# A twelve-layer decoder kernel on eight cores: block-scaled weights rounded on VectorE and turned as a difference on TensorE, their twelve pieces placed anew

## The chip, the cores and the metric

The kernel runs on all eight cores of one Trainium2 chip. Each core takes one of the eight sequences of the batch and computes it alone; weights are loaded by every core. The metric is the device time of one execution in microseconds, that of the slowest core.

## The reference

For each sequence (128 tokens, width 256) the reference runs twelve stages, each with its normalisation of `x` before it: L0 (linear attention), L0x (cross attention), L0F (gated feed-forward), L1 (causal attention), L1x (cross attention with weights and activations rounded to int8 steps), **L1F (gated feed-forward in block floating point)**, L2 (rotary attention), L2x, L2F (a mixture of low-rank experts), L3, L3x, L3F. The change is about L1F's weights:

```python
def _quantize_elem(x, ebits, mfrac, max_norm):
    ax = jnp.abs(x)
    priv = jnp.floor(jnp.log2(jnp.where(ax == 0, 1.0, ax)))
    priv = jnp.maximum(priv, float(-2 ** (ebits - 1) + 2))
    scale = jnp.exp2(priv - mfrac)
    return jnp.clip(jnp.round(x / scale) * scale, -max_norm, max_norm)

def _quantize_mx(x, ebits, mfrac, emax_elem, max_norm):      # blocks of 32 along the last axis
    amax = jnp.max(jnp.abs(xb), axis=-1, keepdims=True)
    sexp = jnp.floor(jnp.log2(jnp.where(amax == 0, 1.0, amax))) - emax_elem
    ...
    return _quantize_elem(xb / 2**sexp, ebits, mfrac, max_norm) * 2**sexp
# activations: _quantize_mx(x, 2, 3.0, 2.0, 7.5); weights: _quantize_mx(w, 2, 1.0, 2.0, 6.0)
```

L1F is down(q(silu(gate(q(h))) * up(q(h)))), with three weights of 256 x 1024 rounded in this way.

## The kernel before, in words

The program is written out by hand for each engine: a list of calls for TensorE (`tensor_program`), ScalarE, VectorE, GpSimd and SyncE. Every engine runs its list in order. `inc` marks an instruction, `at` names the mark that another engine waits for; `Waits` drops repeated waits. `take(bank, mark)` on TensorE waits until the earlier user of a PSUM bank has been read, and notes what will free it next.

**A stage** looks alike throughout: VectorE normalises (`norm`: statistics L1105, `mean`, `ve` L1109, then GpSimd computes `rstd` L1588, then `h` L1113), TensorE turns `h` (`features`, L287), ScalarE copies it out (`hT`, L892), TensorE multiplies by the weights. Attention goes on with scores, four row maxima on VectorE (`maxima`, L1208), their turn (L501), the maxima subtracted by products with `pick`, exponentials on ScalarE (L957), values, reciprocals (`normalise`, L1215) and the output product (`down`). `warm` fills TensorE's waits with bf16 products of the identity (128x512, L266) whose result nobody reads; the `FILL` tables say how many stand where.

**A weight piece.** The three weights lie in `mxraw` (6144 columns, three loads) and are worked off in twelve pieces of 128x512 (`MXW`: weight n, quarter k). For each weight VectorE takes the maxima of its blocks (`mx_block_maxima`, L1292) and makes from them upper and lower bounds and the least rounding constant (`mx_blocks`, into `mxb`). For each piece VectorE does four operations (`mx_weight`, L1316 to L1323): the exponents of the elements, the clip from above into `u`, the constant `c` for each element (1.5 x 2^22 times its power of two, at least that of the block), the clip from below. GpSimd then adds `c` to `u` (L1593), which rounds, and subtracts it again into the bf16 tile `mxq` (L1595). TensorE turns `mxq` in four bf16 transposes (L677), ScalarE copies the bank into `mgT`, `muT` or `mdT`. There are two pairs of `u` and `c` (`mxw`) and two `mxq`, so piece i waits for piece i-2. The activations of L1F are rounded by `mx` and `mx_out` with the same pairs, VectorE doing both last operations, save for the first half of the inner activation, whose two are on GpSimd.

**The order around them.** The pieces stand between the work of other stages: 0 and 1 before L0F, 2 and 3 after VectorE's norm of L0F, 4 and 5 in L1, 6 to 8 in L1x, 9 and 10 after its output is rounded, 11 in L1F. On GpSimd the pieces lie in one queue with `rstd_of` of every stage. On SyncE the load of `toep` waits for piece 7, because it overwrites `mxraw`; behind it wait `ctxR` and the first third of L3F's weights (`t1`), which need L1's down product.

## Time and profile before

| | us |
|---|---|
| three runs | 277.77, 265.07, 277.58 (median 277.58) |
| the profiled execution | 266.41 |
| its span on the slowest core (core 4) | 264.6 |
| spans of the eight cores | 259.0 to 264.6 |
| busy: PE, PEld, DVE, ACT, POOL | 227.0, 168.9, 158.2, 65.6, 63.8 |

Times in the views are microseconds from the start of the span. PE is TensorE's matmuls, PEld its weight loads (they overlap), DVE is VectorE, ACT ScalarE, POOL GpSimd. Much of PE's busy time is fills (182 of them, 50.5 us), so its share says little; what counts is which engine is late where. Instructions overlap at their ends, so the distance from one start to the next is a better price than the duration of one.

### The profile page before, as it was taken

How to read it: one execution, taken by the hardware profiler on the slowest of the kernel's cores; microseconds unless marked ns; L12 is line 12 of the kernel's file. 1: busy time of each engine (PE TensorE's matmuls, PEld its weight loads, DVE VectorE, ACT ScalarE, POOL GpSimd, SP SyncE). 2: the span in 40 equal slices, each digit the busy share in tenths (PEclk: the TensorE clock that was granted, in tenths of full speed). 3: DMA queues.
4: the chain of work that ended last, by engine and by line, in shares of the span. 5: the costliest groups of instructions: out<-in, count | busy, mean ns of one | idle time of the engine just before them, and what ended most of it. 6: DMA issues, size and time to landing. Idle time of an engine off the chain costs nothing.

```text
span 264.6 us, 4542 instructions; the slowest of 8 cores (259.0 to 264.6 us)
## 1 busy us (share of the span) xinstructions
PE 227.0 (86%) x1923; PEld 168.9 (64%) x1923; DVE 158.2 (60%) x334; ACT 65.6 (25%) x144; POOL 63.8 (24%) x63
## 2 busy tenths in 40 slices
PE   6988999999999978566627979999999999598785
PEld 4863746779766666232213957899999967374374
DVE  2568679665548698965696468222654631944812
ACT  2151515140305224112500132202323011121040
POOL 5010004464311372364332400000035000001500
PEclk9799659999999999896898999999999999869999
DMA  5979999897700004900000000600000000000000
GB/s 112 263 198 331 332 335 348 244 311 313 302 17 2 0 2 97 358 5 0 0 1 2 0 2 0 240 0 2 0 2 1 0 2 0 2 0 0 0 2 20
DMA packets 7738, 25.46 MB, mean 96 GB/s; under 512 B 1811, under 2 KB 5139, under 8 KB 6309
## 3 DMA queue, kind: packets, MB, share of 16 engines
q1 hardware_dynamic: 7718, 25.18, 30.0%
q8 instruction: 15, 0.25, 0.4%
q14 instruction: 5, 0.04, 0.1%
HBM read 25.04 MB, written 0.13 MB: 95 GB/s over the span
## 4 chain that ended last, share of the span: by engine, by line
PE 53%; DVE 21%; issue 14%; POOL 6%; ACT 2%; DMA 2%; SPq 0%; POOLq 0%; DVEq 0%; ACTq 0%
PE bank L266 51%; DVE ng L1208 3%; POOL mxw L1593 2%; DVE ng L1168 2%; DMA w<-in_w 2%; POOL E L1580 2%; POOL mxq L1595 1%; DVE h L1113 1%; DVE mxw L1323 1%; DVE mxw L1320 1%; DVE mxw L1318 1%; POOL rstd L1588 1%; DVE mxb L1292 1%; ACT hT L892 1%; DVE mxs L1259 1%
## 5 line engine op out<-in xcount | busy, mean ns | idle before, releaser
L266 PE MATMUL bank<-identb 128*128 128x512 bf16 x182 | 50.5, 416 | 0.5 <-DVE ng L1208 0.4
L1593 POOL TENSOR_TENSOR mxw<-mxw 128x512 f32<-128x512 f32 x13 | 22.2, 1706 | 68.0 <-DVE mxw L1323 63.8
L266 PEld LDWEIGHTS bank<-identb 128*128 128x128 bf16 x182 | 17.8, 106 | 20.1 <-issue 5.5
L1588 POOL TENSOR_TENSOR rstd<-ve,mhalf 128x1 f32<-128x1 f32 x12 | 6.6, 551 | 93.1 <-DVE ve L1109 93.1
L266 PE MATMUL bank<-hT,w 128*128 128x128 f32 x172 | 22.3, 291 | 3.0 <-ACT hT L892 1.8
L266 PEld LDWEIGHTS bank<-hT,w 128*128 128x128 f32 x172 | 21.2, 204 | 4.3 <-issue 2.4
L266 PE MATMUL bank<-nm,pick 128*128 128x128 f32 (+1 forms) x96 | 16.7, 325 | 3.8 <-DVE nm L1144 3.6
L892 ACT COPY hT<-bank 128x128 f32<-128x128 f32 x22 | 4.8, 269 | 57.7 <-PE bank L287 57.7
L266 PEld LDWEIGHTS bank<-nm,pick 128*128 128x128 f32 x96 | 14.1, 223 | 6.9 <-DVE nm L1144 5.3
L1208 DVE TENSOR_REDUCE ng<-bank 128x4 f32<-128x512 f32 x16 | 9.9, 683 | 10.3 <-PE bank L266 10.3
L1595 POOL TENSOR_TENSOR mxq<-mxw 128x512 bf16<-128x512 f32 x12 | 15.6, 1296 | 0.9
L266 PE MATMUL bank<-w1x,w2f 128*128 128x128 f32 x112 | 12.7, 275 | 0.0
L266 PEld LDWEIGHTS bank<-w1x,w2f 128*128 128x128 f32 x112 | 12.6, 192 | 0.0
L1168 DVE TENSOR_REDUCE ng<-bank 128x2 f32<-128x512 f32 x16 | 9.9, 682 | 3.4 <-PE bank L266 3.4
L266 PEld LDWEIGHTS bank<-mxraw 128*128 128x128 f32 x96 | 11.1, 192 | 0.1
L266 PE MATMUL bank<-mxraw 128*128 128x64 f32 x96 | 11.0, 273 | 0.0
L1653 POOL TENSOR_TENSOR E<-E,w1x 128x512 f32<-128x512 f32 (+1 forms) x4 | 4.5, 1133 | 23.5 <-ACT E L990 23.5
L951 ACT ACTIVATE w2f<-bank 128x512 f32<-128x512 f32 x16 | 8.4, 614 | 6.7 <-PE bank L266 6.7
L1113 DVE TENSOR_SCALAR h<-bank,mv,rstd 128x256 f32<-128x256 f32 x8 | 4.4, 544 | 9.5 <-POOL rstd L1588 9.5
L957 ACT ACTIVATE E<-bank 128x512 f32<-128x512 f32 x16 | 8.6, 601 | 5.2 <-PE bank L266 5.2
L677 PE MATMUL bank<-identb,mxq 128*128 128x128 bf16 x48 | 4.4, 227 | 6.4 <-POOL mxq L1595 6.4
L1215 DVE RECIPROCAL o<-bank 128x128 f32<-128x128 f32 x8 | 7.6, 948 | 3.5 <-PE bank L266 3.5
(257 smaller groups left out, 419.6 us busy)
## 6 DMA issues: line engine op xcount, KB each, us to landing
w2f<-in_w2f SPq DMA_DIRECT2D x1, 4104.0 KB, 19.3
mxraw<-in_mx SPq DMA_DIRECT2D x3, 1024.0 KB, 21.1
w0f<-in_w0f SPq DMA_DIRECT2D x3, 1024.0 KB, 15.9
w<-in_t SPq DMA_DIRECT2D x3, 768.0 KB, 7.2
w<-in_w SPq DMA_DIRECT2D x1, 2048.0 KB, 27.5
w0f<-in_w2f SPq DMA_DIRECT2D x1, 2048.0 KB, 7.1
mxraw<-in_ssm SPq DMA_DIRECT2D x1, 2048.0 KB, 10.7
w<-in_w SPq DMA_DIRECT2D x4, 256.0 KB, 4.8
```

The source lines that it names most:

```text
L266: return e.matmul(out, lhsT, rhs, start=start, stop=stop, skip_group_check=True)
L892: e.copy(hT[:, c, :], psum[4 * c][:, 0:128]).then_inc(*inc("hT", L, c))
L951: e.activation(E0[:, u % 2, hd:hd + 2, :], psum[EXPB[u][r]][:, :].rearrange("p (c t) -> p c t", c=2), ACT.Exp, scale=8 ** -0.5).then_inc(* ...
L957: e.activation(E[:, r * 512:r * 512 + 512], psum[4 + r][:, :], ACT.Exp, scale=0.25).then_inc(*inc("exp", L, r))
L1113: e.tensor_scalar(h[:, :], src, mv[:, 0:1], rstd[:, :], ALU.subtract, ALU.mult).then_inc(*inc("norm", L))
L1168: e.tensor_reduce(ng[:, o_:o_ + 2], psum[MAXB[g][r]][:, :].rearrange("p (c s) -> p c s", c=2), AX, ALU.max, negate=True).then_inc(*inc("ne ...
L1208: e.tensor_reduce(ng[:, 4 * r:4 * r + 4], psum[r][:, :].rearrange("p (c w) -> p c w", c=4), AX, ALU.max, negate=True).then_inc(*inc("negma ...
L1215: e.reciprocal(o[:, a * 128:a * 128 + 128], psum[1 + a][:, 128:256]).then_inc(*inc("rec", L, a))
L1580: e.tensor_tensor(pd[:, s, :, :], y5[:, c, s, :, :], qv[:, s, :].unsqueeze(2).broadcast_to([128, 8, 8, 8]), ALU.mult).then_inc(*inc("pq", ...
L1588: e.tensor_tensor(rstd[:, :], ve[:, :], mhalf[:, :], ALU.pow).then_inc(*inc("rstd", L))
L1593: e.tensor_tensor(u, u, c, ALU.add).then_inc(*inc("mxp", *key))
L1595: e.tensor_tensor(dst, u, c, ALU.subtract).then_inc(*inc("mxo", *key))
```

## The change

- GpSimd has no part in the pieces any more. VectorE, after its four operations, does a fifth (`rounded`): `u` minus `c`, where `c` now is made negative, so `u` holds the rounded value with the constant still in it.
- TensorE takes the constant off while it turns (`turned_difference`): for each of the four 128x128 squares, two f32 products with the identity add up in the bank, `u` turned and the negative `c` turned. The bank is now 512 f32 columns wide.
- There are four pairs: two as before, one in the upper halves of `qT` and `kT`, one in `gated` (used by piece 6 alone). `mxb` is doubled. `MXUC` and `MXWAIT` say which pair a piece uses and whose turning it waits for. `mxq` is gone.
- The first half of L1F's inner activation goes the same way (VectorE adds, TensorE subtracts).
- The pieces, the two q8 weights and the block maxima stand elsewhere in the lists, and fills are fewer: L1 7 to 1, L1x 10 to 1, the maxima fills of L1 and L1x replaced by pieces 3 and 6, the two before the values gone in all stages (`FILL_EXP`), `FILL_DOWN` 7 to 3 and 8 to 1, `l1f` 10 to 6.

```diff
-        mxb = cut(sb("mxb", 192)[:, :], 3)
-        mxw = [sb(f"mxw{n}", 1024) for n in range(2)]
+        mxb = [cut(t, 3) for t in (sb("mxb", 192)[:, :], tables[:, 3648:3840])]
+        mxw = [(t[:, 0:512], t[:, 512:1024]) for t in (sb(f"mxw{n}", 1024) for n in range(2))] + [(qT[:, 512:1024], kT[:, 512:1024])]
...
-        mxq = [sb(f"mxq{n}", 512, BF) for n in range(2)]
         gated = sb("gated", 1024)
+        mxw.append((gated[:, 0:512], gated[:, 512:1024]))
...
+        MXUC = (0, 1, 2, 0, 1, 2, 3, 0, 1, 2, 0, 2)
+        MXWAIT = {3: 0, 4: 1, 5: 2, 7: 3, 8: 4, 9: 5, 10: 7, 11: 9}
+        UC_H, UC_I = 1, (0, 1)
...
-        MXBANK = {1: 1, 2: 1, 3: 2, 5: 5, 6: 1, 9: 5, 10: 6}
+        MXBANK = {1: 1, 2: 1, 3: 1, 5: 5, 6: 1, 8: 6, 9: 5, 10: 6}
...
-        FILL = {"L0x": 4, "L0F": 8, "L1": 7, "L1x": 10, "L2": 7, "L2x": 1, "L2F": 1, "L3": 7, "L3q": 4, "L3x": 7, "L3F": 8}
+        FILL = {"L0x": 4, "L0F": 8, "L1": 1, "L1x": 1, "L2": 7, "L2x": 1, "L2F": 1, "L3": 7, "L3q": 4, "L3x": 7, "L3F": 8}
         FILL_MAXIMA = {"L0x": 4, "L1": 5, "L1x": 4, "L2": 4, "L3": 5}
-        FILL_EXP = 2
-        FILL_DOWN = {"L1": 7, "L1x": 8, "L2": 7, "L3": 7, "L3x": 16}
...
+        PIECE = {"L1": 3, "L1x": 6}
+        FILL_DOWN = {"L1": 3, "L1x": 1, "L2": 7, "L3": 7, "L3x": 16}
...
             def softmax_values(L):
                 bk = take(0, "maxlo", L)
-                warm(bk, FILL_MAXIMA[L])
-                if L == "L1x":
-                    mx_weight(6)
+                if L in PIECE:
+                    mx_weight(PIECE[L])
+                else:
+                    warm(bk, FILL_MAXIMA[L])
                 w.wait_ge(*at("negmax", L, 3))
...
-                if L != "L1x":
+                if L not in PIECE:
                     warm(take(1, *result), 2)
...
-                if L == "L1x":
+                if L in PIECE:
                     take(1, *result)
-                warm(psum[1], FILL_EXP)
...
                 scores("L1", kT)
                 softmax_values("L1")
+                q8_weight(0)
                 down("L1", "l1o", [("oT", "L1", c) for c in range(2)], oT, l1o)
...
                 softmax_values("L1x")
+                q8_weight(1)
                 mx_weight(7)
-                q8_weight(1)
                 bk = take(0, "q8", "o")
-                warm(bk, 4)
                 for a in range(2):
                     w.wait_ge(*at("oT", "L1x", a))
                     i = e.transpose(bk[:, a * 128:a * 128 + 128], oT[:, a, :], ident[:, :])
                 i.then_inc(*inc("otok"))
+                mx_weight(8)
                 out_features("L1x", q8t, ("q8", "o"))
                 w.wait_ge(*at("wqdT", 1))
                 down("L1x", "l1xo", [("oTq", "L1x")] * 2, oT, wpdT)
...
                 i.then_inc(*inc("down", "L0F"))
-                for i in range(2, 4):
-                    mx_weight(i)
-
+                mx_weight(2)
...
+            def turned_difference(bk, uc, places):
+
+                for q, to in enumerate(places):
+                    for k in range(2):
+                        i = mm(bk[:, to:to + 128], uc[k][:, q * 128:q * 128 + 128], ident[:, :],
+                               start=q + k == 0, stop=k == 1)
+                return i
 
             def mx_weight(i):
                 n, k = MXW[i]
                 bk = take(mx_bank(i), "mxT", n, k)
-                w.wait_ge(*at("mxo", "w", n, k))
-                bb = bk[:, 0:256].bitcast(BF)
-                for q in range(4):
-                    to = q % 2 * 256 + q // 2 * 128 if n < 2 else q * 128
-                    i_ = e.transpose(bb[:, to:to + 128], mxq[i % 2][:, q * 128:q * 128 + 128], identb[:, :])
-                i_.then_inc(*inc("mxTz", n, k))
+                w.wait_ge(*at("mxr", "w", n, k))
+                turned_difference(bk, mxw[MXUC[i]], [q % 2 * 256 + q // 2 * 128 if n < 2 else q * 128 for q in range(4)]
+                                  ).then_inc(*inc("mxTz", n, k))
...
             def l1f():
-                for i in range(8, 11):
+                for i in range(9, 11):
                     mx_weight(i)
                 bk = take(0, "hqT")
-                warm(bk, 10)
+                warm(bk, 6)
...
                 for half in range(2):
                     bk = take(5 + half, "gqT", half)
                     warm(bk, 6)
+                    if half == 0:
+                        w.wait_ge(*at("mxr", "i", 0))
+                        turned_difference(bk, mxw[UC_I[0]], [f * 128 for f in range(4)]).then_inc(*inc("gqTz", 0))
+                        continue
                     bb = bk[:, 0:256].bitcast(BF)
-                    w.wait_ge(*at("mxo", "i", half))
+                    w.wait_ge(*at("mxo", "i", 1))
                     for f in range(4):
-                        i = e.transpose(bb[:, f * 128:f * 128 + 128],
-                                        gq[:, half * 512 + f * 128:half * 512 + f * 128 + 128], identb[:, :])
-                    i.then_inc(*inc("gqTz", half))
+                        i = e.transpose(bb[:, f * 128:f * 128 + 128], gq[:, 512 + f * 128:640 + f * 128], identb[:, :])
+                    i.then_inc(*inc("gqTz", 1))
                 bk = residual("L1F", 3)
...
             l1()
             for i in range(4, 6):
                 mx_weight(i)
-            q8_weight(0)
             l1x()
...
-            for i in range(2, 4):
-                mx_weight(i)
+            mx_weight(2)
             hT_copy("L1")
...
-            attend("L1")
+            max_hi("L1")
+            mx_weight(3)
+            exps("L1")
+            q8_weight(0)
             for i in range(4, 6):
                 mx_weight(i)
-            q8_weight(0)
...
             max_hi("L1x")
             mx_weight(6)
             exps("L1x")
-            mx_weight(7)
             q8_weight(1)
+            for i in range(7, 9):
+                mx_weight(i)
             oT_copy("L1x")
-            mx_weight(8)
+            mx_weight(9)
             x_copy("L1x")
-            for i in range(9, 11):
-                mx_weight(i)
+            mx_weight(10)
...
-                e.copy(gqT[:, 4 * half:4 * half + 4, :], cut(psum[5 + half][:, 0:256].bitcast(BF), 4)
-                       ).then_inc(*inc("gqT", half))
+                turned = psum[6][:, 0:256].bitcast(BF) if half else psum[5][:, :]
+                e.copy(gqT[:, 4 * half:4 * half + 4, :], cut(turned, 4)).then_inc(*inc("gqT", half))
...
-                a, hi, lo = (mxb[:, j, :] for j in range(3))
+                a, hi, lo = (mxb[n % 2][:, j, :] for j in range(3))
...
-                e.tensor_scalar(a, a, 0.25 * kc, 0.25 * kc * least, ALU.mult, ALU.max).then_inc(*inc("mxb", n, 4))
+                e.tensor_scalar(a, a, -0.25 * kc, -0.25 * kc * least, ALU.mult, ALU.min).then_inc(*inc("mxb", n, 4))
...
-                if i >= 2:
-                    w.wait_ge(*at("mxo", "w", *MXW[i - 2]))
+                if i in MXWAIT:
+                    w.wait_ge(*at("mxTz", *MXW[MXWAIT[i]]))
+                if i == 2:
+                    w.wait_ge(*at("pv0", 3))
+                if i == 6:
+                    w.wait_ge(*at("down", "L0F"))
...
-                a, hi, lo = (mxb[:, j, 16 * k:16 * k + 16].unsqueeze(2).broadcast_to([128, 16, 32]) for j in range(3))
-                u, c = mxw[i % 2][:, 0:512], mxw[i % 2][:, 512:1024]
+                a, hi, lo = (mxb[n % 2][:, j, 16 * k:16 * k + 16].unsqueeze(2).broadcast_to([128, 16, 32]) for j in range(3))
+                u, c = mxw[MXUC[i]]
...
-                e.scalar_tensor_tensor(out=c3, in0=c3, scalar=kc, in1=a, op0=ALU.mult, op1=ALU.max
+                e.scalar_tensor_tensor(out=c3, in0=c3, scalar=-kc, in1=a, op0=ALU.mult, op1=ALU.min
...
+                rounded(MXUC[i], key)
+
+            def rounded(uc, key):
+
+                u, c = mxw[uc]
+                w.wait_ge(*at("mxu", *key, 3))
+                e.tensor_tensor(u, u, c, ALU.subtract).then_inc(*inc("mxr", *key))
...
             norm("L0F", x[:, :], "x", "L0x")
             for i in range(2, 4):
                 mx_weight(i)
-            for half in range(2):
-                gate(half, ("silu0", half), ("gate0", half, 1), 5 + 2 * half, 512, ("gated0", half))
+            gate(0, ("silu0", 0), ("gate0", 0, 1), 5, 512, ("gated0", 0))
             mx_block_maxima(1, range(4))
             mx_blocks(1)
+            gate(1, ("silu0", 1), ("gate0", 1, 1), 7, 512, ("gated0", 1))
+            mx_weight(4)
             norm_sum("L1")
-            mx_weight(4)
+            for i in range(5, 7):
+                mx_weight(i)
             k_copy("L1", 2)
+            mx_block_maxima(2, range(3))
             maxima("L1")
             max_lo("L1")
             q8_weight(0)
-            mx_weight(5)
+            mx_block_maxima(2, (3,))
+            mx_blocks(2)
             normalise("L1")
             norm_sum("L1x")
             w.wait_ge(*at("norm", "L1x"))
             q8(h[:, :], "q")
-            for i in range(6, 8):
+            for i in range(7, 9):
                 mx_weight(i)
-            mx_block_maxima(2, range(2))
             maxima("L1x")
             max_lo("L1x")
-            mx_block_maxima(2, range(2, 4))
-            mx_blocks(2)
             q8_weight(1)
-            mx_weight(8)
+            mx_weight(9)
             normalise("L1x")
             w.wait_ge(*at("otok"))
             q8(psum[0][:, 0:256], "o")
-            for i in range(9, 11):
-                mx_weight(i)
+            mx_weight(10)
             norm_sum("L1F")
             w.wait_ge(*at("norm", "L1F"))
-            w.wait_ge(*at("mxo", "w", 2, 2))
-            mx(h[:, :], 8, 3, 7.5, ("h",), 0)
-            mx_out(gq[:, 0:256], 0, 8, ("h",))
+            w.wait_ge(*at("mxTz", 2, 0))
+            mx(h[:, :], 8, 3, 7.5, ("h",), 0, UC_H)
+            mx_out(gq[:, 0:256], UC_H, 8, ("h",))
             mx_weight(11)
             for half in range(2):
                 gate(half, ("mxsilu", half), ("mxg", half, 1), 2 + 2 * half, 512, ("inter", half))
                 w.wait_ge(*at("inter", half))
                 if half == 0:
-                    w.wait_ge(*at("mxo", "w", 2, 3))
-                if half == 0:
-                    w.wait_ge(*at("mxo", "w", 2, 3))
-                mx(gated[:, half * 512:half * 512 + 512], 16, 3, 7.5, ("i", half), 1 + half)
-            mx_out(gq[:, 512:1024], 2, 16, ("i", 1))
+                    w.wait_ge(*at("mxTz", 2, 2))
+                    mx(gated[:, 0:512], 16, 3, 7.5, ("i", 0), 1, UC_I[0], -1.0)
+                    rounded(UC_I[0], ("i", 0))
+                    continue
+                mx(gated[:, 512:1024], 16, 3, 7.5, ("i", 1), 2, UC_I[1])
+            mx_out(gq[:, 512:1024], UC_I[1], 16, ("i", 1))
             l2x()
...
-            for i in range(2):
-                mx_weight(i)
-            rstd_of("L0F")
-            for i in range(2, 4):
-                mx_weight(i)
-            rstd_of("L1")
-            for i in range(4, 6):
-                mx_weight(i)
-            rstd_of("L1x")
-            for i in range(6, 11):
-                mx_weight(i)
-            rstd_of("L1F")
-            mx_weight(11)
-            w.wait_ge(*at("hqTz"))
-            mx_out(gq[:, 0:512], 1, 16, ("i", 0))
-            rstd_of("L2")
+            for L in ("L0F", "L1", "L1x", "L1F", "L2"):
+                rstd_of(L)
             w.wait_ge(*at("load", "ctxR"))
-            w.wait_ge(*at("mxo", "w", 2, 3))
+            w.wait_ge(*at("mxu", "w", 2, 3, 3))
...
-            w.wait_ge(*at("mxo", "w", 1, 3))
+            w.wait_ge(*at("mxu", "w", 1, 3, 3))
             load(toep, bass.AP(tensor=IN["ssm"].tensor, offset=0, ap=[[1, 128], [384, 16], [1, 256]]), "toep")
```

## Rows read from the trace of the kernel before

**Rows 1.** the page's chain by engine, and a wait: us in total, times, longest

```profile
PE 53%; DVE 21%; issue 14%; POOL 6%; ACT 2%; DMA 2%; SPq 0%; POOLq 0%; DVEq 0%; ACTq 0%
...
DVE h L1113 <- POOL rstd L1588: 11.6, 11, 4.8
```

**Rows 2.** TensorE's timeline before L0F and L1: start, us, instructions

```profile
52.33 0.61 PE L677 MATMUL bank<-identb,mxq 128*128 128x128 bf16 x8
54.50 0.38 PE L287 MATMUL bank<-ident,h 128*128 128x128 f32 x2
55.39 7.38 PE L266 MATMUL bank<-hT,w0f 128*128 128x128 f32 x64 [0.51 <-ACT hT L892]
...
66.50 0.61 PE L677 MATMUL bank<-identb,mxq 128*128 128x128 bf16 x8
67.59 1.67 PE L266 MATMUL bank<-identb 128*128 128x512 bf16 x7
69.10 0.38 PE L287 MATMUL bank<-ident,h 128*128 128x128 f32 x2
```

**Rows 3.** VectorE's timeline, at L0F, L1x and L1F

```profile
52.55 0.41 DVE L1113 TENSOR_SCALAR h<-x,mv,rstd 128x256 f32<-128x256 f32 x1 [0.67 <-POOL rstd L1588]
...
97.52 2.47 DVE L1208 TENSOR_REDUCE ng<-bank 128x4 f32<-128x512 f32 x4
...
107.51 0.95 DVE L1215 RECIPROCAL o<-bank 128x128 f32<-128x128 f32 x1
...
116.99 0.15 DVE L1109 TENSOR_SCALAR ve<-mv 128x1 f32<-128x1 f32 x1
...
121.96 0.54 DVE L1113 TENSOR_SCALAR h<-bank,mv,rstd 128x256 f32<-128x256 f32 x1 [4.82 <-POOL rstd L1588]
...
136.19 1.24 DVE L1265 TENSOR_SCALAR mxl<-mxs 128x16 f32<-128x16 f32 x1
```

**Rows 4.** GpSimd's timeline, ahead of the norm of L1F

```profile
114.39 3.12 POOL L1593 TENSOR_TENSOR mxw<-mxw 128x512 f32<-128x512 f32 x1 [4.05 <-DVE mxw L1323]
```

**Rows 5.** the page's group of weight loads for the projections

```profile
L266 PEld LDWEIGHTS bank<-hT,w 128*128 128x128 f32 x172 | 21.2, 204 | 4.3 <-issue 2.4
```

**Rows 6.** VectorE's timeline: pieces 2 and 3, block maxima, key copy, L1F

```profile
52.88 0.42 DVE L1316 TENSOR_SCALAR mxw<-mxraw 128x512 int32<-128x512 int32 x1
...
55.02 0.42 DVE L1316 TENSOR_SCALAR mxw<-mxraw 128x512 int32<-128x512 int32 x1
...
63.48 2.46 DVE L1292 TENSOR_REDUCE mxb<-mxraw 128x16 f32<-128x512 f32 x4
...
73.67 0.69 DVE L1203 COPY kT<-bank 128x512 f32<-128x512 f32 x1 [2.78 <-PE bank L266]
...
139.09 0.68 DVE L1275 TENSOR_TENSOR mxw<-mxw,mxl 128x512 f32<-128x512 f32 x1
139.81 0.69 DVE L1281 TENSOR_TENSOR mxw<-mxw 128x512 f32<-128x512 f32 x1
```

**Rows 7.** two stretches: us, busy time of each engine, granted clock, DMA

```profile
55.00:63.00 8.00, 7.61 (x66) 7.62 (x67) 3.04 (x7) 2.72 (x5) 6.90 (x4) 1.00 0.93 313
121.90:127.00 5.10, 4.66 (x14) 1.60 (x12) 4.84 (x15) 1.73 (x5) 0.02 (x1) 0.50 0.00 0
```

**Rows 8.** ScalarE's copies before L1, then TensorE's timeline from L1x to L3

```profile
66.92 1.07 ACT L1001 COPY mxT<-bank 128x512 bf16<-128x512 bf16 x2 [5.30 <-PE bank L677]
...
92.31 0.38 PE L287 MATMUL bank<-ident,q8t 128*128 128x128 f32 x2
...
113.46 0.53 PE L536 MATMUL bank<-ident,q8t 128*128 128x128 f32 x2
...
126.14 0.42 PE L688 MATMUL bank<-identb,gq 128*128 128x128 bf16 x2
...
141.28 0.40 PE L705 MATMUL bank<-identb,gq 128*128 128x128 bf16 x4 [0.79 <-DVE gq L1283]
...
233.41 1.08 PE L266 MATMUL bank<-identb 128*128 128x512 bf16 x2
```

More of the change, by code:

```diff
@@ L1245, in q8, with mx @@
                 round8(q8t[:, 0:256], src, q8s[:, 12:13], q8s[:, 13:14], (key,)).then_inc(*inc("q8", key))
-            def mx(src, nb, mbits, top, key, i):
+            def mx(src, nb, mbits, top, key, i, uc, sign=1.0):
                 kc, least = 1.5 * 2.0 ** (23 - mbits), 2.0 ** -100
@@ L1252, in mx @@
                 hi, lo = (mxl[:, 64 * (i % 2) + 32 * n:64 * (i % 2) + 32 * n + nb] for n in range(2))
-                u, c = mxw[i % 2][:, 0:nb * 32], mxw[i % 2][:, 512:512 + nb * 32]
+                u, c = (t[:, 0:nb * 32] for t in mxw[uc])
                 u3, c3 = (t.rearrange("p (n k) -> p n k", k=32) for t in (u, c))
@@ L1275, in mx, with mx_out @@
                 e.tensor_tensor(u3, u3, wide(lo), ALU.max).then_inc(*inc("mxu", *key, 3))
-            def mx_out(dst, i, nb, key):
-                u, c = mxw[i % 2][:, 0:nb * 32], mxw[i % 2][:, 512:512 + nb * 32]
+            def mx_out(dst, uc, nb, key):
+                u, c = (t[:, 0:nb * 32] for t in mxw[uc])
                 w.wait_ge(*at("mxu", *key, 3))
```

26 lines of the change are left out of this document (8 added, 18 removed).

## The prediction

> **What bounds the kernel now.** I read the chain of waits first. TensorE holds 53% of it, VectorE 21%, GpSimd 6% [rows 1]; the wait table beside it has VectorE waiting 11.6 us for `rstd`, 4.8 of them in one place. Then the timelines around the twelve weight pieces. Before L0F TensorE is the late one: it turns pieces 0 and 1 (0.44 us to its next group), fills, and turns `h` at 54.50 [rows 2], though `h` started at 52.55 and took 0.41 [rows 3]. In L1 it is again TensorE by 0.3 us. In L1x VectorE is late: its maxima start only after pieces 6 and 7, and the reciprocals at 107.51 come straight after piece 8 [rows 3]. At L1F both pass the bound to GpSimd: `ve` is written at 116.99, `h` starts at 121.96 [rows 3], because `rstd` is queued behind pieces 9 and 10, the first addition of which took 3.12 us beside VectorE and ends at 117.5 [rows 4]. From there to L2 VectorE's own roundings rule.
>
> **Prices.** A turned piece was four bf16 transposes (0.61 us for eight, 0.22 a piece by start to start). It becomes eight f32 products of 128x128 with fresh weights, which the trace shows only as projections: 64 records, two for a product, in 7.38 us [rows 2], 0.115 a record, so 16 x 0.115 = 1.85 us. Bounds: below, the old 0.22; above, the weight loads unhidden, 204 ns each on their own line [rows 5], 16 x 0.204 = 3.3 us. I take 1.85: same shape, same change of weights, measured back to back. VectorE's four operations of a piece run 2.14 us from start to start (52.88 to 55.02), and a dependent 128x512 addition adds 0.72 (139.09 to 139.81) [rows 6]: 2.86 a piece. A bf16 fill is 1.51/7 = 0.215 us at full clock [rows 2] and 0.43 at half: the granted clock is 0.50 from 121.9 to 127.0 [rows 7], after TensorE had been mostly idle.
>
> **Sum, in the order of the stages** (offsets against the profiled times; minus is earlier).
> - L0F: pieces 0 and 1 stand in front of the eight fills, which stay. 2 x 1.85 - 0.44 = **+3.25**. Nothing hides it, since TensorE already came 1.5 us after `h`. The added additions on VectorE fit in its idle time ahead of the l0x result. Block maxima of `up` move before the second gate (2.46 us of reductions [rows 6], into an idle gap of 2.9); they and the block scales end some 0.3 us after the gate could start, and the second half of the down product needs that gate only 1.8 us later: nothing.
> - L1 entry: one piece, 1.85, then bank 7 must be copied (0.57, with its release, from the two copies in 1.07 [rows 8]) before its mask seed, 0.22, and one fill, 0.22: 66.50 + 2.9 = 69.5 against 69.10 [rows 2]: **+0.45**. VectorE now does pieces 5 and 6 after `h`, 5.7 us in a gap that held one piece and 2.78 us idle before the key copy at 73.67 [rows 6]; the copy slips by about 0.3 beyond the shift, and the mask seeds cover it. Without those seeds it would be paid.
> - L1 maxima: piece 3 uses bank 1, free only when the second of four maxima is read. Two more take 1.24 (2.47/4 each [rows 3]), the turning 1.85: **+0.6**. Behind it the two fills before the values and four of seven before the down product go (-1.3), the q8 turn (0.6) and the exponentials' later start (0.3) come: **-0.4**. Down product of L1: +0.65 without L0F's part.
> - L1x entry: pieces 4 and 5 cost 3.7 instead of 0.44, the q8 turn has left (-0.5), nine fills have left (-1.95): +0.8, now +1.4 at the query's turn of 92.31 [rows 8]. VectorE is free of pieces 7 and 8 at 92.6 + 5.7 = 98.3, so the maxima start +0.8, and piece 6 in bank 1 adds 0.6 again: +1.4. Then VectorE has q8 (2.4) and one piece (2.86) where it had also two block maxima and the scales (2.0): the reciprocals start at +0.1.
> - L1x exit: eight fills at half clock gave the turn of `q8t` at 113.46 [rows 8]. Piece 8 and one fill take 2.1 from 110.3 at full clock: down product about **-1.25**, and piece 10 ends on VectorE at the same 115.05.
> - L1F norm: no piece is queued on GpSimd. `ve` to `h` was 4.97 us; the other ten norms wait 0.68 each ((11.6 - 4.8)/10 [rows 1]) after a `ve` of 0.15, 0.82 together: **-4.15**. `h` is at -5.4.
> - L1F: the turn of the rounded `h` waits for fills today, then for VectorE alone (3.85 from `h`; TensorE has pieces 9, 10 and six fills done 0.4 us earlier): **-0.3**. From it to the last turn, 126.14 to 141.28 [rows 8], VectorE loses the wait for GpSimd (1.17) and two stalls beside GpSimd's sum, one an operation of 16 columns that took 1.24 [rows 3] (together 1.33), and gains one addition (0.72): **-1.8**. L1F in all: -7.5, and with L0F's +3.25: **-4.25**.
> - L2: the values start earlier by two fills, but VectorE's diagonal work lies in front of the reciprocals: nothing. L3: the two fills of 1.08 us stand between the columns and the values [rows 8]; the exponentials and the clock give back half: **-0.5**.
> - SyncE: the toep load is released when piece 7 is clipped, earlier than now; t1 behind it still waits for L1's down product. Nothing.
>
> The profiled execution took 266.4 us (span 264.6 and 1.8 around it): 266.4 - 4.75 = **262** rounded. Of the three runs shown one took 265.07 and two 277.6 to 277.8, so their median stands 11 us above the execution that I sum against.
>
> The change gives TensorE 104 f32 products for 52 bf16 transposes. In the dense stretch of 55 to 63 us on this core the granted clock is 1.00 [rows 7]. The Trainium skill (TensorE: Matmul & The Clock Gate, the caution on the peak-current limiter) says that three cores of a die in dense matmuls pull the whole die to 13/16 of the clock, the more so with real data. By the trace's clock the sum is 262, by that rule 273 (rival 3). The stretches shown have only full and half, so it gets a small chance.
>
> **Rivals.**
> 1. *Half clock at the end of L1F* (0.2). The last six fills now end some 2.5 us before the last turn. In L1x an idle of 1.9 us, one transpose and another of 0.9 were followed by half clock. Then turn, residual, down product and the first fills of L2 run at twice the time: 0.5 + 1.25 + 2.0 against 1.76, +2, and 0.5 in the fills: 264.5. Against: fills ran just before.
> 2. *The products run at the pace of the weight loads* (0.08; slower). On TensorE's path lie pieces 0, 1, 2, 3, 4, 5, 6 and 8; each would cost 1.45 more: +11.6, 273.5. For: the load's mean is 204 ns where the product's pitch is 115. Against: the projections have the same loads. It decides from 1.25 us more a piece.
> 3. *A lower clock of the die in the changed stretch* (0.06). About 50 us of TensorE work lie on the path between 50 and 145 us; at 13/16 instead of 1.00 that is +11.5: 273. It decides from 9.7 us, nearly all of it.
> 4. *TensorE's turnings stay hidden better than I put it* (0.2). If banks 1 and 7 are free at once and VectorE's pieces leave no gap, the +0.45 and twice +0.6 fall away, and L3 gives the full 1.0: another -2: 259.5.
> 5. *The change does little* (0.06): if TensorE's lateness in L1x (+1.4) is not absorbed before the reciprocals, and the norm wait is partly taken by piece 10: 265 to 266.
>
> **Chances.** The forecast, 260 to 263.5, has 0.4. Two per cent, about what a measurement here can tell from no change, is 5.3 us: the bound at 261.1 cuts the forecast near its lower end. Faster: rival 4 and 0.18 of the forecast, 0.38. Slower: rivals 2 and 3, 0.14. The rest 0.48. The range, 257 to 271, leaves out most of rivals 2 and 3 and a little below rival 4.
>
> **What would show it.** Right: `h` of L0F unchanged and its turn 3.2 us later; VectorE's wait for `rstd` nowhere above 0.7; no GpSimd tensor work between 40 and 140 us except `rstd`; `h` of L1F 2 us earlier and that of L2 4 us earlier; turnings of 16 records in 1.85. Wrong: turnings over 2.5 us, half clock at 137 us, or reciprocals of L1x over 1 us later than 107.5 plus L0F's 3.25.

## The result, and the profile after

The four executions of the changed kernel took 261.82 to 278.3 us, median 267.65; four of the kernel before, on the same chip, 265.07 to 277.77, median 271.53. Two of the four on each side had a lower granted clock on some cores of a die and are left out of the ratios here and below. The ratio is 0.9855, with a 95% interval of 0.981 to 0.990; the plain means of the two executions that stay on each side, 262.3 and 265.3 us, would give 0.989. The change gains 1.1 to 1.5%: clear of the noise, but inside the 2% that I called "no change". The profiled execution took 262.77 us (span 261.0, core 0) where that of before took 266.41 (span 264.6, core 4): -3.6 where the sum said -4.75.

The page of the changed kernel: span, busy times, the chain by engine, and the waits that answer to [rows 1].

```profile
span 261.0 us, 4724 instructions; the slowest of 8 cores (254.3 to 261.0 us)
...
PE 231.6 (89%) x2026; PEld 184.6 (71%) x2026; DVE 163.4 (63%) x347; ACT 66.1 (25%) x144; POOL 25.0 (10%) x37
...
PE 53%; issue 20%; DVE 17%; ACT 3%; POOL 3%; DMA 2%; SPq 0%; POOLq 0%; ACTq 0%
...
POOL rstd L1615 <- DVE ve L1123: 197.3, 12, 34.6
...
DVE h L1127 <- POOL rstd L1615: 7.4, 11, 0.7
```

GpSimd has nothing left but `rstd` in the middle of the kernel, and VectorE's longest wait for it fell from 4.8 us to 0.7. VectorE's and GpSimd's shares of the chain fell by 4 and 3 points.

The best measure of each stage is the time from one normalization `h` to the next, read on VectorE's timeline. Where the granted clock is the same it agrees on all cores to about 0.1 us, so stages can be compared although the slowest core is another one. In us:

| from `h` to `h` | before, core 4 | after, core 0 | measured | in the sum |
|---|---|---|---|---|
| L0F to L1 | 15.66 | 18.78 | +3.12 | +3.25 |
| L1 to L1x | 21.57 | 22.04 | +0.47 | +0.65 |
| L1x to L1F | 32.18 | 27.60 | **-4.58** | **-6.05** |
| L1F to L2 | 22.62 | 20.51 | -2.11 | -2.1 |
| L2 to the end | | | -0.7 | -0.5 |
| `h` of L0F itself | 52.55 | 52.75 | +0.2 | 0 |

The last column takes the prediction's offsets apart: without the part of L0F, `h` of L1x is at +0.65 and `h` of L1F at -5.4, which makes -6.05. One row is off by more than 0.2 us (two of the others are right by luck, as shown further down). TensorE's timeline shows why (start, us, instructions, idle before and its releaser). First core 0, at L0F and in L1x:

```profile
52.54 3.73 PE L272 MATMUL bank<-ident,mxw 128*128 128x128 f32 x32
56.11 1.89 PE L272 MATMUL bank<-identb 128*128 128x512 bf16 x8
57.84 0.38 PE L293 MATMUL bank<-ident,h 128*128 128x128 f32 x2
...
100.32 1.17 PE L272 MATMUL bank<-w,qT 16*128 16x128 f32 x32 [0.74 <-ACT qT L986]
101.32 1.07 PE L272 MATMUL bank<-qT,w 16*128 16x128 f32 x32
102.90 3.25 PE L272 MATMUL bank<-ident,gated 128*128 128x128 f32 x16 [0.51 <-DVE ng L1222]
```

Then core 2, the only one of the eight on which the third group is short:

```profile
98.83 1.17 PE L272 MATMUL bank<-w,qT 16*128 16x128 f32 x32 [0.74 <-ACT qT L986]
99.82 1.07 PE L272 MATMUL bank<-qT,w 16*128 16x128 f32 x32
101.41 2.02 PE L272 MATMUL bank<-ident,gated 128*128 128x128 f32 x16 [0.52 <-DVE ng L1222]
```

Pieces 0 and 1 at L0F are 32 records in 3.73 us, 1.87 a piece; from their start to that of the fills it is 3.57, 1.79 a piece. The price of 1.85 holds, and 3.57 less the old 0.44 is the +3.12 of the first row to 0.01. Piece 6 (`gated`, between the scores and the turned maxima of L1x) took 2.02 us on core 2 and 3.25 to 3.61 on the other seven. A window over that group gives the granted clock (third figure from the end), on core 1 and then on core 2:

```profile
97.90:101.30 3.40, 3.40 (x17) 3.38 (x17) 1.05 (x2) 0.00 (x0) 0.00 (x0) 0.52 1.10 377
...
101.40:103.30 1.90, 1.89 (x17) 1.85 (x17) 1.10 (x2) 0.00 (x0) 0.00 (x0) 1.00 0.66 160
```

0.52 against 1.00: seven cores ran this piece at half clock, after two pauses of 0.74 and 0.51 us in which TensorE waited for ScalarE's copy of the query and for VectorE's second maximum. On core 2 the interval L1x to L1F is 26.28 us, against 26.13 in the sum; on the others 27.6 to 27.9. Behind the reciprocals nothing differs: core 2 has them 17.40 us after `h` and core 0 18.73, and from there to `h` of L1F it is 8.88 and 8.87.

L3 holds a second place of this kind, which the row "L2 to the end" hides. There TensorE waits 2.52 us ahead of the products that subtract the maxima. Core 0 and then core 1 of the changed kernel:

```profile
227.03 3.68 PE L272 MATMUL bank<-nm,pick 128*128 128x128 f32 x16 [2.52 <-DVE nm L1158]
...
222.23 2.05 PE L272 MATMUL bank<-nm,pick 128*128 128x128 f32 x16 [2.52 <-DVE nm L1158]
```

In the kernel before all eight cores took 3.67 or 3.68 us for these products, and 27.42 to 27.84 from `h` of L3 to `h` of L3x. In the changed kernel five cores (1, 3, 5, 6, 7) took 2.04 to 2.16 us and 25.84 or 25.85 to L3x; the other three took 3.12 to 3.68 and 26.97 to 27.45. Core 2, which escaped in L1x, is one of the three, and it had a granted clock of 0.50 from 137.0 to 140.3 us as well. So the cleanest measure of the whole change is the mean of the eight cores over all stages concerned: from `h` of L0F to `h` of L3F it was 199.6 us before (199.2 to 199.7 on seven cores, 201.3 on core 7) and is 195.2 after (194.7 to 195.9), which is -4.5.

VectorE at L1F on core 0, which answers to [rows 3] (116.99, 121.96) and [rows 4]:

```profile
119.07 0.69 DVE L1349 TENSOR_TENSOR mxw<-mxw 128x512 f32<-128x512 f32 x1
...
120.36 0.15 DVE L1123 TENSOR_SCALAR ve<-mv 128x1 f32<-128x1 f32 x1
121.17 0.54 DVE L1127 TENSOR_SCALAR h<-bank,mv,rstd 128x256 f32<-128x256 f32 x1 [0.66 <-POOL rstd L1615]
```

From `ve` to `h` it is 0.81 us, where it was 4.97.

### The profile page after: what moved, and what is told of

It reads as the page before. It is cut to its first block, busy times and chain, and to the rows that moved or that the text cites. A ratio compares the mean times of both kernels' runs of the same rounds, so it can differ in the third digit from the quotient of the medians.

```text
span 261.0 us, 4724 instructions; the slowest of 8 cores (254.3 to 261.0 us)
## 1 busy us (share of the span) xinstructions
PE 231.6 (89%) x2026; PEld 184.6 (71%) x2026; DVE 163.4 (63%) x347; ACT 66.1 (25%) x144; POOL 25.0 (10%) x37
## 4 chain that ended last, share of the span: by engine, by line
PE 53%; issue 20%; DVE 17%; ACT 3%; POOL 3%; DMA 2%; SPq 0%; POOLq 0%; ACTq 0%
PE bank L272 51%; DVE ng L1222 2%; DMA w<-in_w 2%; DVE ng L1182 2%; POOL E L1607 2%; DVE mxraw L1470 2%; DVE o L1229 1%; POOL rstd L1615 1%; DVE h L1127 1%; ACT hT L905 1%; DVE stats L1119 1%; PE bank L293 1%; DVE qT L1349 1%; ACT L970 0%; DVE qT L1342 0%
## 5 line engine op out<-in xcount | busy, mean ns | idle before, releaser
L272 PE MATMUL bank<-identb 128*128 128x512 bf16 x129 | 32.2, 380 | 0.1
L272 PEld LDWEIGHTS bank<-identb 128*128 128x128 bf16 x129 | 12.1, 98 | 12.6 <-issue 0.7
L272 PEld LDWEIGHTS bank<-nm,pick 128*128 128x128 f32 x96 | 14.3, 226 | 7.4 <-DVE nm L1158 5.8
L272 PE MATMUL bank<-ident,mxw 128*128 128x128 f32 x128 | 15.6, 276 | 2.0 <-DVE mxw L1349 1.5
L272 PEld LDWEIGHTS bank<-ident,mxw 128*128 128x128 f32 x128 | 15.0, 192 | 2.8 <-DVE mxw L1349 2.0
L1119 DVE BATCH_NORM_STATS2 stats<-bank 128x6 f32<-128x256 f32 x8 | 3.4, 431 | 9.6 <-PE bank L272 9.5
L272 PE MATMUL bank<-E,tables 128*32 128x128 f32 x224 | 8.7, 305 | 0.2 <-ACT E L970 0.2
L272 PE MATMUL bank<-hT,w2f 128*128 128x128 f32 x72 | 8.7, 278 | 0.0
```

What stands on the lines that cost most here:

```text
L272: return e.matmul(out, lhsT, rhs, start=start, stop=stop, skip_group_check=True)
L1119: e.bn_stats(stats[:, :], src).then_inc(*inc("stats", L))
```

## The experiments

My theory was that the sum is right but for one thing, the half clock under piece 6, and that this clock comes from what TensorE does just before it. Rivals: the toep load that now runs there (the load moved in time with the change); and, for the gain itself, that the order of GpSimd's queue cost the 4.15 us rather than its work. Intervals below are from `h` to `h`, as in the table.

**Fills behind the query's wait.** Changed kernel plus three fills of 128x512 in L1x:

```
                 seed("L1x")
+                warm(psum[0], 3)
                 scores("L1x", kTx)
```

> The changed kernel with three fills (0.65 us) put into L1x, between the query projection and the scores, where TensorE waits 0.74 us for the query copy. Theory A (activity): piece 6 was turned in 3.25 to 3.6 us on seven of eight cores because TensorE had paused ahead of it and half clock was granted; with the pause filled the clock stays at 1.00, the turning takes 1.9 us and the norm of L1x to that of L1F falls from 27.9 to 26.3 us, some 1.5 us of the total. Theory B (the toep load, which now runs beside it, is what lowers the clock): fills change nothing, the turning stays at 3.3 us or more and the interval at 27.9.

TensorE on core 1:

```profile
96.34 0.82 PE L272 MATMUL bank<-identb 128*128 128x512 bf16 x3 [0.74 <-ACT qT L987]
97.10 1.17 PE L272 MATMUL bank<-w,qT 16*128 16x128 f32 x32
98.09 1.07 PE L272 MATMUL bank<-qT,w 16*128 16x128 f32 x32
99.68 2.02 PE L272 MATMUL bank<-ident,gated 128*128 128x128 f32 x16 [0.52 <-DVE ng L1223]
```

`seed`, ahead of the fills, takes the bank that the query's copy has to free, so both pauses stayed and the scores came 0.76 us later. Yet piece 6 took 2.02 us on all eight cores, and the interval was 27.04 on all, 26.28 + 0.76. So these two pauses don't bring half clock by themselves. Elsewhere three cores lost: L1F to L2 took 21.52 and 22.03 on two, L1 to L1x 23.59 on a third. The time, 262.45 us median (258.37 to 263.35), can't be told from the changed kernel's.

**The load elsewhere.** The toep load waits for the turned maxima of L1x:

```
-            w.wait_ge(*at("mxu", "w", 1, 3, 3))
+            w.wait_ge(*at("maxT", "L1x"))
```

> The changed kernel with the toep load held back until L1x's maxima have been turned, so that no load runs while piece 6 is turned. Theory A (TensorE's pauses): half clock as before, 3.3 to 3.6 us on most cores, interval L1x to L1F 27.9 us. Theory B (the load beside it): the clock stays at 1.00, 1.9 us, interval 26.3 us on every core.

Piece 6 on core 1 (the last three figures are granted clock, share of the DMA engines and GB/s):

```profile
97.30:100.70 3.40, 3.38 (x17) 3.17 (x17) 1.11 (x2) 0.00 (x0) 0.00 (x0) 0.55 0.02 5
```

It took 3.40 to 3.48 us on six cores and 2.02 on two (5 and 7); the interval was 27.74 to 27.82 and 26.29. The half clock is there with the DMA engines idle beside it: that rival is out. Which cores escape changes from run to run.

**Fills in the wait.** The same three fills directly behind the query's projection, ahead of the seed:

```
                 project(bk, ..., hT, False, L="L1x").then_inc(*inc("qz", "L1x"))
+                warm(psum[0], 3)
                 seed("L1x")
```

> The changed kernel with three fills right behind the query projection of L1x, ahead of the wait for the query copy; in the first try they stood behind that wait, and cost 0.75 us themselves. Theory A (with TensorE busy in that pause the clock is not lowered at piece 6): all eight cores turn piece 6 in 2.0 us and the norm of L1x to that of L1F takes 26.3 us. Rival (the first try helped because everything behind it came later, not because TensorE was busier): most cores at 3.3 us and more and 27.8 again.

TensorE on core 0, in L1x and at the end of L1F, then a window there:

```profile
94.26 0.81 PE L272 MATMUL bank<-identb 128*128 128x512 bf16 x3
...
97.74 2.02 PE L272 MATMUL bank<-ident,gated 128*128 128x128 f32 x16 [0.52 <-DVE ng L1223]
...
126.30 2.05 PE L272 MATMUL bank<-ident,mxw 128*128 128x128 f32 x16 [1.54 <-DVE mxw L1350]
...
131.90 0.61 PE L721 MATMUL bank<-identb,gq 128*128 128x128 bf16 x4 [2.26 <-DVE gq L1299]
```

```profile
132.00:135.00 3.00, 3.00 (x15) 2.13 (x16) 0.51 (x2) 0.59 (x1) 0.00 (x0) 0.50 0.00 0
```

L1x to L1F is 26.29 on all eight: the theory's whole 1.3 us. But L1F to L2 became 21.7 to 22.0 on seven cores (20.51 on core 5). In this run the half clock stands at the end of L1F instead, behind pauses of 1.54 and 2.26 us: rival 1's place. 26.29 + 21.9 = 48.2 against 27.6 + 20.5 = 48.1 to 27.9 + 20.5 = 48.4: nothing won. The profiled execution took 263.0. The same pauses stand in the changed kernel at full clock (0.40 us for the four-record turn at 138.38 there, 0.61 here).

**And the next pause filled.** The same, with 12 and 15 fills instead of 6 and 6 at the end of L1F:

```
-                    warm(bk, 6)
+                    warm(bk, (12, 15)[half])
```

> The changed kernel with the three fills in L1x's pause and with TensorE's two waits at the end of L1F filled as well (12 and 15 fills instead of 6 and 6, in waits of 1.54 and 2.26 us). With L1x's fills alone the norm of L1x to that of L1F took 26.3 us on all cores, but L1F to L2 took 21.7 to 22.0 on seven of eight, half clock being granted from the last turn on. Theory (it is TensorE's pause of 2.26 us, behind one of 1.54, that brings it): 26.3 and 20.5 on all eight cores. Rival (the clock falls once wherever the work thins, and filling one place only moves it): 20.5 here, but one of L1, L1x, L2 at over 1 us more on most cores.

26.28 and 20.52 on all eight cores: the theory's figures, 1.3 to 1.6 us less than on the seven cores of the changed kernel. But L3 gives it back. Core 0 there:

```profile
220.84 3.68 PE L272 MATMUL bank<-nm,pick 128*128 128x128 f32 x16 [2.52 <-DVE nm L1159]
```

These products now took 2.98 to 3.68 us on all eight cores, and L3 to L3x 27.35 to 27.48, where five cores of the changed kernel had 25.84. From `h` of L0F to `h` of L3F the eight cores took 194.8 us in the mean, against 195.2. The rival (filling one place only moves the half clock) named L1, L1x and L2; it held in L3, and two filled pauses are worth 0.3 us of the whole. The execution itself took 264.95, as core 3 reached `h` of L0F only at 55.85 (the other seven at 46.9 to 48.2): what lies ahead of L0F scatters by more than the gain.

**L0F without fills.** Changed kernel, in the table of fills:

```
-        FILL = {"L0x": 4, "L0F": 8, ...
+        FILL = {"L0x": 4, "L0F": 0, ...
```

> The changed kernel without the eight fills ahead of L0F's turn of h. Theory (TensorE is late there, by the two turnings of 3.7 us and the fills of 1.7 us behind them): the norm of L0F to that of L1 falls from 18.8 to 17.1 us, total -1.7 us. Rival (without fills TensorE's clock falls to half in L0F, whose 64 records of 7.4 us would then take up to twice as long): interval 18.8 or more.

TensorE on core 0:

```profile
51.69 0.38 PE L293 MATMUL bank<-ident,h 128*128 128x128 f32 x2
52.96 7.27 PE L272 MATMUL bank<-hT,w0f 128*128 128x128 f32 x63 [0.89 <-ACT hT L905]
```

L0F to L1 17.43, so -1.35 where eight fills are worth 1.7: the idle ahead of the products grew from 0.51 to 0.89, since `hT` now queues on ScalarE behind the copy of piece 1 (51.89, 0.59 us). The products took 7.27 us, so the rival, half clock in L0F, is out. 259.18 us median (259.04 to 259.23); ratio to the kernel before 0.9785 (0.970 to 0.987), which leaves open whether it is over 2%. Not all of that is the eight fills. Six of the cores (not 3 and 4) turned piece 6 in 2.02 us behind the same two pauses, and took 26.28 or 26.29 from L1x to L1F. From `h` of L0F to `h` of L3F the mean of the cores fell by 2.4 us, 1.35 of which are the fills; the rest is where half clock fell, which the change was not made for.

**Pieces 0 and 1 left to GpSimd.** The changed kernel, but these two are rounded by GpSimd into bf16 and turned as before, in four bf16 transposes each:

```
-                rounded(MXUC[i], key)
+                if i >= 2:
+                    rounded(MXUC[i], key)
...
+            for i in range(2):
+                u, c = mxw[i]
+                e.tensor_tensor(u, u, c, ALU.subtract)
+                e.tensor_tensor(mxq[i][:, :], u, c, ALU.add)
```

> The changed kernel with pieces 0 and 1 alone done as in the kernel before: GpSimd rounds them into bf16, TensorE turns them with four transposes each. Theory: the +3.1 us of L0F is all the price of two f32 turnings on TensorE's path, so the norm of L0F to that of L1 goes back from 18.8 to 15.6 us and the total falls by 3.1 us; GpSimd is idle there and its queue has no norm waiting. Rival (VectorE beside GpSimd loses what TensorE gains, or the bound passes to VectorE's pieces 2 and 3 and the gate): less than 1.5 us comes back.

L0F to L1 15.58 to 15.67 (15.40 on core 6): the whole +3.12 of that stage is these two turnings, and it isn't needed, as GpSimd is free there. From `h` of L0F to `h` of L3F the mean fell from 195.2 to 192.1. Its price lies on VectorE, in a stretch with room (core 1):

```profile
38.03 0.68 DVE L1351 TENSOR_TENSOR mxw<-mxw,mxb 128x512 f32<-128x512 f32 x1
...
38.97 1.77 DVE L1346 TENSOR_TENSOR mxw<-mxraw,mxb 128x512 f32<-128x512 f32 x1
40.66 1.77 DVE L1348 SCALAR_TENSOR_TENSOR mxw<-mxw,mxb 128x512 f32<-128x512 f32 x1
```

Two operations took 1.77 us instead of 0.68 while GpSimd added from 38.80. On core 6 it was the other way round: GpSimd's first operation took 3.20 us and VectorE's operations kept their 0.69. 259.65 us median (256.83 to 261.89); ratio 0.9762 (0.965 to 0.987), again not settled at 2%.

**The queue's order alone.** Kernel before, with `rstd` of L1F ahead of pieces 9 and 10 on GpSimd:

```
-            for i in range(6, 11):
+            for i in range(6, 9):
                 mx_weight(i)
             rstd_of("L1F")
-            mx_weight(11)
+            for i in range(9, 12):
+                mx_weight(i)
```

> The kernel before with one move: on GpSimd the rstd of L1F stands ahead of pieces 9 and 10 instead of behind them. Theory (the 4.15 us of the norm are a place in a queue and can be had alone): norm of L1x to L1F 28.0 instead of 32.2 us, and norm of L1F to L2 unchanged at 22.6. Rival (the wait of the rounding of h for piece 10, whose pair it uses, takes over; GpSimd still needs its 7 us for the two pieces, now after rstd): L1x to L1F 28, but L1F to L2 up by some 4 us, to 26 to 27, so that nearly nothing is won. VectorE's additions on TensorE's side of the change would then be what makes the gain real.

GpSimd and then VectorE on core 2:

```profile
111.84 0.55 POOL L1588 TENSOR_TENSOR rstd<-ve,mhalf 128x1 f32<-128x1 f32 x1 [6.87 <-DVE ve L1109]
...
114.92 1.26 POOL L1593 TENSOR_TENSOR mxw<-mxw 128x512 f32<-128x512 f32 x1
116.26 1.26 POOL L1595 TENSOR_TENSOR mxq<-mxw 128x512 bf16<-128x512 f32 x1
```

```profile
112.43 0.54 DVE L1113 TENSOR_SCALAR h<-bank,mv,rstd 128x256 f32<-128x256 f32 x1 [0.66 <-POOL rstd L1588]
117.63 0.42 DVE L1259 TENSOR_REDUCE mxs<-h 128x8 f32<-128x256 f32 x1 [4.66 <-POOL mxq L1595]
```

`h` comes 4.16 us earlier (28.02 against 32.18), and VectorE then waits 4.66 for piece 10: L1F to L2 is 27.23 (28.73 on three cores), together 55.25 against 54.80. The order gains nothing, as the rival said. What the change gains at L1F it gains by taking the additions off GpSimd.

**The fills behind the columns.** Kernel before:

```
-        FILL_EXP = 2
+        FILL_EXP = 0
```

> The kernel before with the two fills ahead of the values left out in all four attentions, nothing else. Theory (as in the sum): in L2 nothing, 21.9 us from norm to norm; in L1 and L1x nothing either, since VectorE's piece 5 and piece 8 stand in front of the reciprocals, 21.6 and 32.2; L3 0.5 us shorter. Rival (the fills keep the clock up): one of the intervals grows by over 1 us on some cores.

L1 to L1x 21.28 on all eight (-0.3, where I expected nothing), L1x to L1F unchanged (32.18), L2 to L2x too (21.90, but 22.23 on core 6), L3 to L3x 27.02 to 27.44, 0.35 less in the mean of the cores. So the fills alone give L3 a little less than the sum's 0.5, with the products behind its pause still at half clock on all eight cores (3.39 to 3.68 us). The 25.84 of five cores of the changed kernel is the clock.

**Another bank.** Pieces 3 and 6 go to bank 0, which is free, and the maxima are turned in bank 1:

```
-        MXBANK = {1: 1, 2: 1, 3: 1, 5: 5, 6: 1, 8: 6, 9: 5, 10: 6}
+        MXBANK = {1: 1, 2: 1, 3: 0, 5: 5, 6: 0, 8: 6, 9: 5, 10: 6}
...
                 if L in PIECE:
                     mx_weight(PIECE[L])
+                    bk = take(1, "maxlo", L)
...
```

> The changed kernel with pieces 3 and 6 turned in bank 0 and the maxima turned in bank 1, the other way round than now. Bank 0 is read by the first of the four maxima, bank 1 by the second. Theory (the pieces' wait for their bank is what puts the turning of the maxima behind the last maximum): TensorE starts the piece some 0.5 us earlier; the norm of L1 to that of L1x falls from 22.04 by 0.3 to 0.5, unless VectorE's chain of q8 and block scales takes over; in L1x the interval falls by 0.5 to 0.6 from 27.9 at half clock or 26.3 at full clock. Rival (the scores end no earlier than the bank is free): under 0.2 in both.

Core 1:

```profile
95.09 1.17 PE L272 MATMUL bank<-w,qT 16*128 16x128 f32 x32 [0.74 <-ACT qT L987]
96.09 1.07 PE L272 MATMUL bank<-qT,w 16*128 16x128 f32 x32
97.09 2.05 PE L272 MATMUL bank<-ident,gated 128*128 128x128 f32 x16
```

The piece follows the scores without the pause of 0.51 us, at full clock. L1 to L1x 21.49 (-0.55) and L1x to L1F 25.72 on seven cores: 0.56 below core 2's 26.28. Core 3 had half clock in both stages (23.04 and 27.35; its piece 6 took 3.58 us though nothing paused ahead of it but the 0.74). L1F to L2 was 20.51 to 21.53. The execution took 259.09 us. So the sum's two entries of +0.6 for the maxima were right in size, and they were the price of the bank.

**Everything together.** The diffs of pieces 0 and 1, of L0F without fills, of bank 0 and of the end of L1F, and beside them these:

```
                 if L not in PIECE:
                     warm(take(1, *result), 2)
+                else:
+                    warm(psum[2], 2)
...
                 project(bk, ..., hT, False, L="L1x").then_inc(*inc("qz", "L1x"))
+                warm(psum[0], 3)
                 seed("L1x")
```

> All that the runs showed together: pieces 0 and 1 on GpSimd and bf16, no fills ahead of L0F's turn of h, banks 0 and 1 exchanged for pieces 3 and 6, three fills in L1x's pause, two in each pause behind the turned maxima of L1 and L1x, 12 and 15 at the end of L1F. Norm to norm: L0F 14.3 (15.6 - 1.35), L1 21.5, L1x 25.7, L1F 20.5; in all 7.2 us less than the changed kernel's 18.8 + 22.0 + 27.9 + 20.5, about 255 to 256 us, a ratio to the kernel before of 0.96. Rival (the gains meet VectorE's chain of pieces, which nothing here shortens): L1 or L1x keep 0.5 or more of their present length, ratio 0.97.

In each of its eight executions a die had cores at a lower granted clock (267.37 to 278.82 us, median 273.41), so it has no ratio; of the kernel before, 5 of 11 executions beside it had such cores. In the profiled execution the six other cores all show the same stages, from L0F to L2: 14.79, 21.49, 25.72 and 20.51. The spans of such cores were 247.4 to 255.1 in all eight.

**The path alone.** The same without any added fill, so only these of the changes to the changed kernel are left:

```
+                if i >= 2:
+                    rounded(MXUC[i], key)
...
+        FILL = {"L0x": 4, "L0F": 0, ...
...
+        MXBANK = {1: 1, 2: 1, 3: 0, 5: 5, 6: 0, 8: 6, 9: 5, 10: 6}
```

> The same without any of the fills for the clock: pieces 0 and 1 on GpSimd and bf16, no fills ahead of L0F's turn, the banks exchanged. L0F 14.3, L1 21.5; L1x 25.7 on the cores that keep full clock and 27.3 on those that don't, or the loss of 1.0 to 1.5 in L1F instead. Theory: the slowest core is 1 to 1.5 us behind the version with the fills. Rival (fills don't matter for the slowest core, whose early stages decide): equal to it within 0.5 us.

Two of its five executions enter the ratio, 255.95 and 256.43 us, where the kernel before took 265.38 to 267.52 beside it: **0.9607** (0.9555 to 0.966), faster. The other three took 257.75, 278.54 and 279.77. The stages: 14.78, 21.49 (23.04 on core 5), 25.73 (27.19 on core 1), 20.5 to 22.03. L0F comes out at 14.8 instead of 14.3, again for ScalarE: the two bf16 pieces' copies (1.08 us) stand ahead of `hT`.

**With fills in the two pauses.** The path alone, and:

```
+                warm(psum[0], 3)
                 seed("L1x")
...
-                    warm(bk, 6)
+                    warm(bk, (12, 15)[half])
```

> The version with the path changes (pieces 0 and 1 on GpSimd and bf16, no fills ahead of L0F's turn, banks exchanged) plus the fills in L1x's pause (3) and at the end of L1F (12 and 15), without the two behind the turned maxima. Theory: L1x 25.7 and L1F 20.5 on all undisturbed cores, L0F 14.8, L1 21.5 with an odd core at 23.0; slowest core of an execution with both dies at the same clock 0.5 to 1.5 us under the version without fills, 255 us, ratio 0.955. Rival (fills add nothing for the slowest core, since L0x's clock decides that): 256 us as without.

Three of its seven executions enter the ratio, 254.31, 254.42 and 256.66 us: 0.9612 (0.952 to 0.970), no different from the last, so the 0.5 to 1.5 us of the theory aren't shown. L1F to L2 is 20.52 and L1x to L1F 25.73 on every core, where they were up to 22.03 and 27.19; core 5 kept 23.03 from L1 to L1x, and L3 to L3x is still 25.82 to 27.44. From `h` of L0F to `h` of L3F the eight cores of the profiled executions took 189.2 us in the mean, and 190.1 without the fills (195.2 in the changed kernel).

## Why the prediction was right or wrong

**Two steps failed.** The first is L1x: "the reciprocals start at +0.1", with TensorE's lateness of +1.4 absorbed, and with it the -6.05 from `h` to `h`. Against `h` of L1x that step puts the reciprocals at 17.73 - 0.55 = 17.18 us. Core 2 has 17.40 and core 0 18.73. At full clock the lateness is absorbed, as the step says, but for 0.2; the rest, 1.33, is piece 6 at half clock, 3.25 us where the sum has 1.85. I carried the price of a turning from [rows 2], a dense stretch, into a place with two pauses from which four fills and nine fills ahead had just been taken. I had seen half clock after pauses ([rows 7]) and put it only at the end of L1F. That it is the clock is shown by the granted 0.52 and 1.00, and that fills near the pause cure it in this place: ahead of the wait or behind it, the piece takes 2.02 us on all eight cores, and with those ahead L1x to L1F becomes 26.29, where the sum has 26.13. That it is not the load is shown too. Two of the prediction's own signs of being wrong had come: a turning over 2.5 us, and the reciprocals of L1x at 112.30 on core 0, 1.55 later than 107.5 plus 3.25.

**The second** is the comparison with the runs. I saw one execution of 265.07 us and two at 277.6 to 277.8, summed against 266.4, and forecast 262.0, a time without a lowered clock. The profiled execution came to 262.77, 0.8 off; the median of four was 267.65, 5.65 off, because two of the four again had cores at a lower granted clock. The two executions of 277.6 to 277.8 were grounds to put such a one into the central time.

**Point by point.** L0F: +3.12 for +3.25; leaving the two pieces to GpSimd takes back 3.15. L1: +0.47 for +0.65, in part by luck. The turn of `h` came 0.95 us after `h` where it was 0.89, so of the +0.45 at the entry only 0.06 came. But the key copy behind pieces 5 and 6 started 6.19 us after `h` instead of 5.46, TensorE waited for it, and the scores began 0.39 later (7.68 for 7.29), for which the sum has nothing:

```profile
72.48 0.38 PE L293 MATMUL bank<-ident,h 128*128 128x128 f32 x2
...
78.46 0.82 PE L272 MATMUL bank<-cmask,identb 128*128 128x512 bf16 x3 [0.16 <-DVE kT L1217]
79.21 1.17 PE L272 MATMUL bank<-kT,qT 16*128 16x128 f32 x32
```

L1F's norm: `ve` to `h` is 4.16 us shorter, for 4.15. L1F: -2.11 for -2.1. L2: nothing. L2 to the end: -0.7 for -0.5 on the slowest cores, and this is luck too: it was 119.7 to 120.0 us before, and is 118.0 on five cores, 119.2 to 120.2 on three, by where half clock fell in L3. The price of the two fills there is about 0.35. The mean over the eight cores, -4.5 for the sum's -4.75, is near only because L1x's missing 1.3 to 1.6 and the 1.2 that L3 gave beyond the sum on five cores offset each other in part. On the slowest cores: the half clock and the small rest in L1x +1.47, L0F -0.13, L1 -0.18, the end -0.2, core 0's later `h` of L0F +0.2: -4.75 + 1.16 = -3.6, the measured difference of the spans.

**Rivals.** 1, half clock at the end of L1F: in the changed kernel only on core 2, from 137.0 to 140.3 us, for 0.2 in L1F and 0.6 in L2; in the run with fills in L1x's wait on seven cores, at 1.2 to 1.5 us where I said 2.5. Its mechanism was the right one, at the wrong pause. 2, the pace of the weight loads: refuted by 1.87 us a piece at L0F and 2.02 in L1x at full clock. 4, better hidden turnings: refuted for L1x, but the +0.45 at L1's entry did fall away; the bank's 0.55 to 0.56 is real and came back when the bank was changed. 5: that lateness in L1x isn't absorbed happened in part, through the clock.

3, a lower clock: the profiled execution doesn't have it, and others have it, in both kernels. These are windows of 20 us in one execution of the kernel with everything together, on core 2 and on core 0 of the same die:

```profile
120.00:140.00 20.00, 19.54 (x105) 12.22 (x104) 16.77 (x43) 5.25 (x9) 0.00 (x0) 0.81 0.00 0
...
120.00:140.00 20.00, 18.27 (x119) 12.10 (x117) 14.19 (x34) 4.20 (x9) 4.26 (x3) 1.00 0.00 1
```

Granted clock 0.81 on one and 1.00 on the other; spans 271.9 and 254.5 us; L1 to L1x 24.66 and 21.48. The level is that of the Trainium skill (TensorE: Matmul & The Clock Gate, the caution on the peak-current limiter), 13/16. That page has it for a whole die; here cores 2 and 3 had it and cores 0 and 1 didn't. The kernel before has such executions too (two of four, as the changed kernel), so the change doesn't bring them about alone. Whether more work on TensorE makes them more frequent isn't shown; eight of eight for the kernel with everything together, against 5 of 11 beside it, speaks for it.

**What stays open.** Why core 2 escaped, and which cores do, isn't settled; with the fills ahead of L0F's turn left out, 45 us earlier, six of eight did. Nor is how much of the pause and how much of the work between pauses lowers the clock: fills behind the pause cured it as well as fills in it. The pause of 2.52 us in L3, worth 1.1 to 1.6 us on a core that loses there, got no fills in any run. The stage ahead of L0F, in which the slowest core is chosen (a granted clock of 0.83 from 20 to 50 us on core 0, 1.00 on core 1, with `h` of L0F at 52.75 and 47.70), was not tried.

## What to carry to other kernels

A price read at full clock holds only where the clock stays full: when a change thins out TensorE's work around a wait, price what follows at both levels, and look for every pause near it, not only the longest. Filling a pause cured the place and then cost it again further on; judge such a fix by the whole kernel, on all cores. When work is taken off a shared helper engine, take off only what stands in somebody's way: two pieces left to GpSimd were worth 3.15 us, and what stood against a wait had to go. Compare stages by intervals between the same two events on all cores; they showed 0.5 us surely where the kernel's time scattered by several.
